# Reordered fill stages, more filler matmuls, and row copies issued ahead of the x loads in a normalise, grouped-convolution and small-MLP kernel

### Which function is being tuned?

```python
x = x + conv_block(ln_c(x))            # x: (32, 56, 56, 128) float32
#   conv_block(u): h = relu(bn(u @ w1))            1x1, 128 -> 64
#                  h = relu(bn(conv3x3(h, w2)))    32 groups of 2 channels
#                  h = bn(h @ w3)                  1x1, 64 -> 128
#                  return relu(h + u)
t = x as tokens of 128 channels
t = t + ffn(ln_t(t))
#   ffn(u): threshold flags at 0.5, argmax over 16-wide fields (nibbles), two rows of 40 features,
#           three 40x40 layers for "add" and for "sub" weights, selected by the flags,
#           rounded results put back as 2 * one_hot at columns 32.. and 36.., a carry at column 40,
#           all of it added to u
```

### What was edited?

Six edits. WARM goes from 7 to 8 (one more filler of 512 columns at the start). In the fill steps 2 to 4 one more filler of 256 columns follows conv1. In steps 6 to 13 SyncE issues copy_rows ahead of load. In ScalarE's step 5, roots(4) moves from ahead of win_out(2) to behind zt_out(3). On VectorE, stats1(4, 0) moves from the end of step 5 into step 6, behind all four parts of inverse(3). In steps 6 to 8, moments comes ahead of the next group's stats1 part 0.

```diff
--- before.py
+++ after.py
@@ -78,7 +78,7 @@
 
 
 FIRST_TILES = 4
-WARM = 7
+WARM = 8
 KEEP_WARM = 5
 STEPS = GROUPS + 12
 
@@ -320,8 +320,8 @@
                         at(step, GROUPS, load)
                         at(step - 4, GROUPS, copy_rows)
                     elif step < DRAINS:
+                        at(step - 4, GROUPS, copy_rows)
                         at(step, GROUPS, load)
-                        at(step - 4, GROUPS, copy_rows)
                         at(step - 11, GROUPS, store)
                     else:
                         at(step - 4, GROUPS, copy_rows)
@@ -520,6 +520,7 @@
                         at(step - 5, GROUPS, conv2, -1)
                         at(step - 2, KEEP_WARM, keep_warm)
                         at(step - 2, GROUPS, conv1)
+                        at(step - 2, KEEP_WARM - 2, keep_warm)
                         at(step - 5, GROUPS, conv3)
                     elif step < LAST_ROWS:
                         at(step - 8, GROUPS, features)
@@ -689,10 +690,13 @@
                     if step < FILLED:
                         at(step - 2, GROUPS, normalise_act, 0)
                         at(step - 2, GROUPS, normalise_act, 1)
-                        at(step - 1, GROUPS + BEHIND, roots)
+                        if step < FILLED - 1:
+                            at(step - 1, GROUPS + BEHIND, roots)
                         at(step - 3, GROUPS, win_out, 0)
                         at(step - 3, GROUPS, win_out, 1)
                         at(step - 2, GROUPS, zt_out)
+                        if step == FILLED - 1:
+                            at(step - 1, GROUPS + BEHIND, roots)
                         at(step - 5, GROUPS, h2_out)
                     elif step < LAST_ROWS:
                         if step == FILLED:
@@ -1092,19 +1096,22 @@
                         at(step - 2, GROUPS, stats1, 3)
                         at(step - 2, GROUPS + BEHIND, moments)
                         at(step - 4, 1, fold_conv3)
-                        if step == FILLED - 1:
-                            at(step - 1, GROUPS, stats1, 0)
                     elif step < FEATURED:
                         at(step - 12, GROUPS, post, 5)
                         at(step - 7, 1, split_layer0)
                         at(step - 3, GROUPS + BEHIND, inverse, 0)
                         at(step - 12, GROUPS, post, 6)
+                        if step == FILLED:
+                            at(step - 3, GROUPS + BEHIND, inverse, 1)
+                            at(step - 3, GROUPS + BEHIND, inverse, 2)
+                            at(step - 3, GROUPS + BEHIND, inverse, 3)
+                            at(step - 2, GROUPS, stats1, 0)
                         at(step - 2, GROUPS, stats1, 1)
-                        at(step - 3, GROUPS + BEHIND, inverse, 1)
+                        at(step - 3, GROUPS + BEHIND if step > FILLED else 0, inverse, 1)
                         at(step - 12, GROUPS, post, 7)
-                        at(step - 3, GROUPS + BEHIND, inverse, 2)
+                        at(step - 3, GROUPS + BEHIND if step > FILLED else 0, inverse, 2)
                         at(step - 9, GROUPS, features, 3)
-                        at(step - 3, GROUPS + BEHIND, inverse, 3)
+                        at(step - 3, GROUPS + BEHIND if step > FILLED else 0, inverse, 3)
                         at(step - 12, GROUPS, post, 8)
                         at(step - 9, GROUPS, features, 4)
                         at(step - 9, GROUPS, features, 5)
@@ -1123,8 +1130,8 @@
                         at(step - 11, GROUPS, post, 3)
                         at(step - 7, GROUPS, stats2, 3)
                         at(step - 11, GROUPS, post, 4)
+                        at(step - 2, GROUPS + BEHIND, moments)
                         at(step - 1, GROUPS, stats1, 0)
-                        at(step - 2, GROUPS + BEHIND, moments)
                         at(step - 8, GROUPS, features, 0)
                         at(step - 8, GROUPS, features, 1)
                         at(step - 8, GROUPS, features, 2)
```

### What did one profiled run look like?

One profiled execution on the slowest core, in us unless ns is written; L12 is line 12 of the kernel. 1 busy time (PEld: TensorE's weight loads), 2 busy tenths in 40 slices (PEclk: granted clock), 3 DMA queues, 4 the chain that ended last, 5 costly groups with the idle time before them and its releaser, 6 DMA issues.

```text
span 170.4 us, 4382 instructions; the slowest of 8 cores (167.2 to 170.4 us)
## 1 busy us (share of the span) xinstructions
PE 149.6 (88%) x1412; PEld 94.5 (55%) x1412; DVE 148.6 (87%) x642; ACT 114.1 (67%) x227; POOL 102.5 (60%) x231
## 2 busy tenths in 40 slices
PE   7956789968989999999999999999989898987850
PEld 3425344434466674847576675757556565766630
DVE  0587695998999799899999999997969997999982
ACT  3066787575688878788887878788664646466620
POOL 8669525160607759293957849394908986595500
PEclk9997899999999999999999999999999999999997
DMA  5586662235050505046180504132220202002364
GB/s 124 181 196 237 124 173 50 57 105 164 4 166 0 158 0 154 5 120 151 75 186 19 165 4 139 24 114 57 89 71 0 112 2 108 0 6 108 125 232 184
DMA packets 6726, 16.98 MB, mean 100 GB/s; under 512 B 944, under 2 KB 2992, under 8 KB 6704
## 3 DMA queue, kind: packets, MB, share of 16 engines
q1 hardware_dynamic: 6560, 16.56, 32.9%
q10 hardware_dynamic: 144, 0.15, 0.6%
HBM read 7.13 MB, written 6.42 MB: 80 GB/s over the span
## 4 chain that ended last, share of the span: by engine, by line
PE 62%; ACT 15%; DVE 7%; DMA 6%; issue 6%; POOL 2%; SPq 0%; ACTq 0%; POOLq 0%
PE p L411 16%; PE pm L481 11%; PE p L481 8%; PE p L428 5%; PE p L386 5%; PE pt L367 5%; DMA x_sb<-x_dram 5%; PE ph L468 4%; ACT h_sb L631 4%; ACT zt_sb L605 3%; PE p L498 3%; ACT win L619 2%; PE pt L512 2%; DVE stats L916 1%; POOL z_sb L814 1%
## 5 line engine op out<-in xcount | busy, mean ns | idle before, releaser
L800 POOL TENSOR_SCALAR o_sb<-o_sb,rs_sb 128x128 f32<-128x128 f32 x98 | 49.1, 513 | 3.1 <-DVE feat L1008 3.0
L814 POOL TENSOR_SCALAR z_sb<-x_sb,rs_sb 128x128 f32<-128x128 f32 x60 | 34.7, 590 | 2.7 <-POOL rs_sb L788 2.7
L411 PE MATMUL p<-win,late_sb 128*32 128x448 f32 x336 | 34.3, 539 | 1.9 <-ACT win L619 1.6
L784 POOL TENSOR_SCALAR rs_sb<-stats 128x14 f32<-128x14 f32 x19 | 4.5, 239 | 50.3 <-DVE rs_sb L962 50.3
L428 PE MATMUL p<-w_sb,h_sb 128*64 128x128 f32 x392 | 24.5, 276 | 3.7 <-ACT h_sb L631 3.4
L631 ACT ACTIVATE h_sb<-p,bn_bias,bn_scale 64x448 f32<-64x448 f32 x28 | 20.2, 721 | 11.2 <-PE p L411 10.9
L916 DVE BATCH_NORM_STATS2 stats<-x_sb 128x6 f32<-128x256 f32 x56 | 21.6, 413 | 4.6 <-DMA x_sb<-x_dram 4.5
L428 PEld LDWEIGHTS p<-w_sb,h_sb 128*64 128x64 f32 x392 | 21.1, 137 | 7.8 <-ACT h_sb L631 7.8
L664 ACT ACTIVATE h_sb<-ph 123x512 f32<-123x512 f32 (+1 forms) x38 | 19.8, 522 | 6.8 <-PE ph L468 6.1
L619 ACT ACTIVATE win<-p,bn_bias,bn_scale 64x448 f32<-64x448 f32 x28 | 20.2, 721 | 3.3 <-PE p L386 2.8
L411 PEld LDWEIGHTS p<-win,late_sb 128*32 128x32 f32 x336 | 10.6, 109 | 21.2 <-issue 18.5
(11 more groups left out here) (95 smaller groups left out, 244.3 us busy)
## 6 DMA issues: line engine op xcount, KB each, us to landing
out_dram<-o_sb SPq DMA_DIRECT2D x14, 448.0 KB, 2.8
x_sb<-x_dram SPq DMA_DIRECT2D x13, 448.0 KB, 4.7
win<-win SPq DMA_DIRECT2D x24, 114.0 KB, 2.7
late_sb<-late_dram SPq DMA_DIRECT2D x1, 544.0 KB, 4.8
win<-win SPq DMA_DIRECT2D x4, 85.5 KB, 2.2
x_sb<-x_dram SPq DMA_DIRECT2D x1, 256.0 KB, 4.1
x_sb<-x_dram SPq DMA_DIRECT2D x1, 192.0 KB, 4.1
early_sb<-early_dram ACTq DMA_DIRECT2D x1, 145.0 KB, 4.2
```

What stands on the lines that cost most here:

```text
L411: last = nc.tensor.matmul(p2[32 * b:32 * b + 32, 0:NH].rearrange("p (k a) -> p k a", k=NK), v2_sb[:, h, dx + 1, HALF * o:HALF * o + HALF], ...
L800: last = nc.gpsimd.tensor_scalar(o_sb[:, v, j], o_sb[:, v, j], rs_sb[:, w, 2, NJ + j:NJ + j + 1], rs_sb[:, w, 1, NJ + j:NJ + j + 1], ALU.m ...
L814: last = nc.gpsimd.tensor_scalar(z_sb[:, v, j], x_sb[:, v, j], rs_sb[:, v, 0, j:j + 1], rs_sb[:, v, 1, j:j + 1], ALU.mult, ALU.add)
```

### How fast was the old version?

| What | Before |
|---|---|
| time, median of 3 runs (range) | 172.56 us (172.22 to 174.27) |
| profiled execution, its own time | 172.16 us |
| its span, slowest core (all 8 cores) | 170.4 us (167.2 to 170.4) |
| TensorE matmul busy | 149.6 us, 88% |
| VectorE busy | 148.6 us, 87% |
| ScalarE busy | 114.1 us, 67% |
| GpSimd busy | 102.5 us, 60% |
| mean granted TensorE clock, cores 0 to 7 | 0.987, 0.995, 0.985, 0.993, 0.994, 0.987, 0.991, 0.986 |

### What happened to the run time?

Faster: a run takes 1.1% less time than it did.

The kernel after takes 170.94 us (median of 4 runs, 170.79 to 171.97) against 172.94 us (172.22 to 174.27) for the kernel before, run in turn with it. The ratio is 0.9891, with a 95% interval of 0.985 to 0.9932: faster by 1.1%, clear of noise and within 2%.

The account below looks back on a forecast made before the run. The prediction took the fill to be one chain of engines waiting for each other, with the gap before conv2 of group 2 on TensorE counting. 172.56 - 0.8 - 0.6 + 0.25 gave about 171.4 us, range 170.1 to 172.8.

Parts of the forecast that it names:

- The clock: TensorE on the slowest core, 14.6 to 18.0 us: extra fillers may prevent the clock's fall to 0.55, counted as 0.6 us gained.
- the fillers' own time: Fill step 4 on TensorE: one filler between conv1 and the transposition ahead of conv2 of group 0, about 0.25 us lost.
- The row copies: Conv2 of group 2 starts 1.6 us earlier with copies ahead of the load of x; VectorE can use 0.8 us.
- The statistics and the root: Fill, VectorE and ScalarE: moving the statistics and the root changes about 0.1 us either way.
- The sum: Whole kernel: 172.56 - 0.8 - 0.6 + 0.25, about 171.4 us, faster but within 2%.
- The slower end: Fill: loads of x behind the copies come late for their statistics, fillers delay conv2 at full clock: 173.3 us.

### Why was the prediction right in its number, and where its steps failed?

The measured 170.94 us lies 0.46 below the forecast of 171.4 us, inside the range, and it is faster within 2% as said.

The main cause: the time is that of the slowest of eight cores, and the change takes away delays in the fill that put one core or another behind: falls of TensorE's clock above all, then waits of a 3x3 convolution for row copies issued behind a load, and holds of VectorE by statistics whose input was late. In runs of both kernels on one chip the slowest core's span fell from 170.99 to 169.07 us, the mean of all cores by 0.57 us, and the cores on which TensorE had kept its clock by 0.14 us at most. Before, a core with a fall was the slowest in 12 of 17 runs; after, no core of six runs had one.

- **The clock.** I had counted 0.6 us for a fall of TensorE's clock seen on the slowest core, less 0.25 us for the fillers' own time. The mechanism was right. Without the fillers, all else as changed, the kernel took 171.50 us instead of 170.87, and 12 of 88 core records showed the fall instead of none of 48 (in four more runs of the changed kernel one of 32 did). That net of 0.63 us, known to some 0.4, stands against my net 0.35, and the term was probably under-sized, because the fall wasn't an accident of one profile: before, 32 of 136 records had it, and such a core was the slowest in 12 of 17 runs. With the fillers alone it still came on 7 of 96. It came only behind gaps of 1.25 us or more between matmuls, at 6 of 32 such gaps, and the fillers make these rare: 5 on 40 cores in place of 27 on 32. On cores that kept their clock the fillers cost 0.2 to 0.3 us.
- **The row copies.** I had read the wait of conv2, the 3x3 convolution on TensorE, as one on the row copies behind a load of x, worth 0.8 us, which was all that VectorE could use. The reading was right: with the old order in an otherwise changed kernel, conv2 waited 2.61 us for a copy that took 5.5 us to land, and with the copies first they land in 2.3 us and conv2 of that group waits on no core. The term looks over-sized: putting the old order back cost 0.48 us of time, known to some 0.4, and 0.14 us on the mean core. On the unchanged kernel the copies first shortened the stretch between the first and third residual by 0.53 us, from 13.81 to 13.28; in the changed kernel it is 13.66, and 13.94 with the old order put back, 0.3 us. What I didn't see is that the other edits take part of this back: the statistics, moved behind the inverse, now stand in VectorE's busy time, and the transposition waits 0.46 us for the normalisation on the slowest core.
- **The statistics and the root.** This step failed. I had given the moved statistics of group 4 and the moved root "about 0.1 us either way", from the rows of the slowest core, where x of group 4 had landed at 15.78 us and VectorE was idle anyway. On another core it landed at 18.2, and the next group's statistics, first in VectorE's order, held the inverse of group 3 by 1.96 us; that core ended only 0.3 us before the slowest. With the statistics behind the inverse none of 40 cores was held, even where x landed 8.6 us after its issue; with them ahead of it 14 of 32 cores were. The price is 0.2 to 0.3 us of the stretch between the first and third residual (13.66 and 13.60 us in two profiles, against 13.39 with the statistics put back). So the traces show the step wrong, but not what it is worth in time: the moved statistics alone gave a ratio of 0.9968 (0.9934 to 1.0001).
- **The sum.** I added terms along one core, which gave a gain of 1.15 us; measured in turn it was 2.0 us (172.94 to 170.94), so the sum was too small, and its closeness to the time owes something to my starting from 172.56. For the slowest of eight such a sum fails: on one chip the statistics alone gave a ratio of 0.9968, the fillers alone 0.9995 and the copies first alone 1.0028, none clear of 1, and on another all edits together gave 0.9885. That each part alone leaves another delay to set the slowest core fits this, and is argued from the traces.
- **The slower end.** I had feared loads of x that come late behind the copies. From residual 3 on, the slowest core needed 118.6 us after and 118.7 before, so they cost nothing there.

What stays open: how the 1.92 us divide. The fillers' 0.63 and the copies' 0.48 us were measured by undoing each alone; about 0.8 us are left for the statistics, the moved root and the swapped moments and for what the parts do together, and none of these figures is known better than to 0.4 us. The statistics were put back on another chip, and their ratio of 0.9968 (0.9931 to 1.0004) overlaps that of the whole, 0.9885 (0.983 to 0.994). The root and the moments were not tried alone. With the copies first alone, falls came on 21 of 64 records, and why is not known. Nor does the change touch the row copies of group 1: with the statistics alone moved, they landed late on two cores and held conv2 of group 0 by 1.37 and 2.10 us, which no profile of the changed kernel shows.

### What carries over to other kernels?

Where the time is that of the slowest of several cores, read the fill of every core, not only of the slowest: delays that come by chance (a late load, a fall of the clock) trade places from run to run, and taking one away can show nothing while the others are there. On an engine that runs in program order, put nothing that waits for a load ahead of work whose inputs are ready, even if in the profile at hand the load was in time. In a queue, issue a small transfer that the next matmul waits for ahead of a large one that is needed steps later.

### What was not expected of the hardware?

- The same load of 448 KB, issued at 8.8 to 11.8 us behind 544 KB of weights, landed between 4.9 and 8.6 us after its issue on the 72 cores of nine profiles.
- TensorE fell to half clock on some cores and not on others with the same code: 28 of 192 records on one chip and 32 of 136 on the other, in the profiles always behind a gap of 1.25 to 2.35 us in the fill, and at 6 of 32 gaps of 1.25 us or more. Such a core ended 1.5 to 1.8 us later (169.90 against 168.39, and 170.38 against 168.59).
- From 42 to 160 us the granted clock was 1.00 on all eight cores of both kernels, with TensorE 88 and 89% busy over the span.
